# Decoder block on one core: turning x1 by blocks on VectorE in part one, and loading it turned in part two

### What is the reference?

```python
x = _layernorm(x + attn(x))           # causal, one head of 512, ALiBi slope
x = _layernorm(x + xattn(ctx, ctx, x, mask))   # 16 heads of 32, 154 keys
x = _layernorm(x + ffn(x))
# attn:  scores = (x @ W_qk) @ x.T / sqrt(512) + (kpos - qpos) * slope; softmax over kpos <= qpos; @ (x @ W_v.T)
# xattn: q = x @ Wq.T; softmax(q k.T / sqrt(32)) v per head; @ Wo.T
# ffn:   V = x @ Wv.T + bv; gate scores r = V @ Wg.T + bg and c = norms of Wp V, both normalised over 8 experts;
#        top 2 experts; hidden silu(V @ W1[e].T + b1) with 32 units each; out = V + sum_e w_e (h_e @ W2[e].T + b2)
```

### What was edited?

Part one gets three more steps for each tile, two tiles behind. `xt` turns x1 on VectorE, in one `transpose` instruction that turns each 32 x 32 block within itself; `xh` takes the high half on ScalarE; `xl` the low half on VectorE, in place. GpSimd's queue stores both halves (256 KB each, in pieces of 512 bytes) to DRAM. Part two loads both halves of a group's turned x1 with eight DMAs, which put the blocks in their places; the row form of x1 is loaded only as the residual. The `x1T` steps on TensorE, ScalarE and VectorE are gone, and so is the tile that they read. `SCHEDULE` has a new order: `gate` and `x2T` steps are moved, and the loads of SyncE (`res`, `keys`, `values`, `rows`) are steps of the same list. In `norm`, GpSimd copies the ends of the rows before it spreads the inverse sums instead of after. The first matmul operand read from `x1T` now has 16 pieces of 32 columns at a stride.

```diff
                 turned = [*vs[0], step("qT", i + 1)]
-                steps += weighted(i - 1, ([step("exps", i), *splits, step("q", i + 1)], turned, [], vs[1]))
+                steps += weighted(i - 1, ([step("exps", i), *splits, step("q", i + 1), *turn(i - 2)],
+                                          [*turned, *high(i - 2)], [], [*vs[1], *low(i - 2)]))
             else:
                 ahead = [[step("xT", j, ahead=True)] if more else [] for j in range(LEAD)]
-                steps += weighted(i - 1, ([step("exps", i), step("v", i), *ahead[0]], ahead[1], ahead[2], []))
+                steps += weighted(i - 1, ([step("exps", i), step("v", i), *ahead[0], *turn(i - 2)],
+                                          [*ahead[1], *high(i - 2)], [*ahead[2], *low(i - 2)], []))
         if more:
             between = [[step(name, 0, ahead=True)] for name in ("q", "qT", "v")] + [[]]
         else:
             between = [[], [step("w", 0)], [step("w", 1)], [step("w", 2), step("w", 3)]]
-        between[1].insert(0, step("x1", NT - 2))
-        between[3].insert(0, step("x1", NT - 1))
+        between[1] = [step("x1", NT - 2), *turn(NT - 2), *between[1]]
+        between[2] = [*high(NT - 2), *between[2], *low(NT - 2)]
+        between[3] = [step("x1", NT - 1), *turn(NT - 1), *between[3], *high(NT - 1), *low(NT - 1)]
...
+        x1T_out = [split(f"x1T{i}", [P, 4, C, Q]) for i in range(2)]
...
+                        if i > 1:
+                            pool.wait_ge(x1t_ready, b * NT + i - 1)
...
+                    for j in [i - 2] * (i > 1) + [i - 1] * (i == NT):
+                        pool.wait_ge(x1T_ready, b * NT + j + 1)
+                        for part in range(2):
+                            pool.dma_start(x1T_d[part][bass.ds(b * (NT // 4) + j // 4, 1), :, j % 4].rearrange("g j p n -> p (g j) n"),
+                                           x1T_out[j % 2][part][:].bitcast(F32).rearrange("p j c n -> p j (c n)")) \
+                                .then_inc(x1T_stored[j % 2], 16)
...
+                    elif what == "xh":
+                        act.wait_ge(x1t_ready, b * NT + i + 1)
+                        high, low = x1T_out[i % 2]
+                        act.activation(high[:], low[:].bitcast(F32), ACT.Copy).then_inc(x1T_hi_ready, 1)
...
+                    elif what == "xt":
+                        dve.wait_ge(x1_ready, b * NT + i + 1)
+                        dve.wait_ge(x1T_stored[i % 2], 32 * (b * (NT // 2) + i // 2) + 16)
+                        turned = x1T_out[i % 2][1][:].bitcast(F32)
+                        dve.transpose(turned.rearrange("p j c n -> p c j n"),
+                                      r[:].rearrange("p (c j n) -> p c j n", c=C, j=4)).then_inc(x1t_ready, 1)
+                    elif what == "xl":
+                        dve.wait_ge(x1T_hi_ready, b * NT + i + 1)
+                        high, low = x1T_out[i % 2]
+                        dve.tensor_tensor(low[:], low[:].bitcast(F32), high[:].bitcast(F32),
+                                          ALU.subtract).then_inc(x1T_ready, 1)
                 assert chain.n in (0, chain.per_pass)
...
     SCHEDULE = """
-        pT.0.0 pT.0.1 xq.3 norm.1 qe.3 ranks pT.0.2 scores.2 x1T.0 wo.0 gate_exp exps.2.0 wa.0 wo.1 exps.2.1 wa.1 split.0
-        pT.1.0 pT.1.1 wo.2 norm.2 weigh x1T.1 pT.1.2 x2.0 scores.3 x1T.2 wa.2 wo.3 x2.1 exps.3.0 inv.0 pv.0 wa.3 exps.3.1 om.0 oT.0
-        pT.2.0 pT.2.1 yv.0 norm.3 hT.0 pT.2.2 x2.2 scores.4 x1T.3 yw.0 ye.0 xq.0 x2.3 exps.4.0 qe.0 exps.4.1 split.1
-        pT.3.0 pT.3.1 yv.1 norm.4 ys.0 hT.1 pT.3.2 scores.5 x2T.0 yw.1 ye.1 y.0 inv.1 pv.1 exps.5.0 exps.5.1 om.1 oT.1
-        pT.4.0 pT.4.1 yv.2 norm.5 ys.1 hT.2 pT.4.2 scores.6 x2T.1 yw.2 ye.2 y.1 gate.0 exps.6.0 ga.0 exps.6.1
-        pT.5.0 pT.5.1 yv.3 norm.6 ys.2 hT.3 pT.5.2 scores.7 x2T.2 yw.3 ye.3 y.2 inv.2 pv.2 exps.7.0 exps.7.1 om.2 oT.2 split.2
-        pT.6.0 pT.6.1 gate.1 norm.7 ys.3 x2T.3 ga.1 pT.6.2 scores.0 xq.1 qe.1 y.3 gate.2 exps.0.0 ga.2 exps.0.1 split.3
+        pT.0.0 pT.0.1 xq.3 norm.1 qe.3 ranks pT.0.2 scores.2 values wo.0 gate_exp exps.2.0 wa.0 wo.1 exps.2.1 wa.1 split.0
+        pT.1.0 pT.1.1 wo.2 norm.2 res.0 weigh pT.1.2 rows x2.0 scores.3 wa.2 wo.3 x2.1 exps.3.0 inv.0 pv.0 wa.3 exps.3.1 om.0 oT.0
+        pT.2.0 pT.2.1 yv.0 norm.3 res.1 pT.2.2 x2.2 hT.0 scores.4 x2T.0 yw.0 ye.0 x2.3 exps.4.0 exps.4.1 split.1
+        pT.3.0 pT.3.1 gate.0 norm.4 ga.0 res.2 ys.0 yv.1 pT.3.2 hT.1 scores.5 x2T.1 yw.1 ye.1 y.0 inv.1 pv.1 exps.5.0 exps.5.1 om.1 oT.1
+        pT.4.0 pT.4.1 yv.2 norm.5 res.3 ys.1 hT.2 pT.4.2 scores.6 x2T.2 yw.2 ye.2 y.1 gate.1 exps.6.0 ga.1 exps.6.1
+        pT.5.0 pT.5.1 yv.3 norm.6 ys.2 hT.3 pT.5.2 scores.7 x2T.3 yw.3 ye.3 y.2 inv.2 pv.2 exps.7.0 exps.7.1 om.2 oT.2 split.2
+        pT.6.0 pT.6.1 keys xq.0 norm.7 qe.0 ys.3 pT.6.2 scores.0 xq.1 qe.1 y.3 gate.2 exps.0.0 ga.2 exps.0.1 split.3
         pT.7.0 pT.7.1 gate.3 norm.0 ga.3 pT.7.2 scores.1 tanh xq.2 moments exps.1.0 silu qe.2 inv.3 pv.3 exps.1.1 om.3 oT.3
     """
...
-    TRANSPOSES = ("x1T", "pT", "x2T", "hT", "inv")
-    SPLIT = ("x1T", "x2T", "hT")
+    TRANSPOSES = ("pT", "x2T", "hT", "inv")
+    SPLIT = ("x2T", "hT")
...
-        x1 = sb("x1", [P, T, D])
         x1_res = [sb(f"x1_res{i}", [P, D]) for i in range(2)]
-        x1T = split("x1T", [P, C, TR])
+        x1T = split("x1T", [P, T * 4, C, Q])
...
 
-            def load_x1(g):
-                sp.dma_start(x1[:], x1_d[bass.ds(g * T, T)].rearrange("t p n -> p t n")).then_inc(x1_in, 16)
+            def load_x1T(g):
+                for part in range(2):
+                    tiles = x1T_d[part][bass.ds(g, 1)].rearrange("g j t (a k) n -> j k (g t a) n", a=4)
+                    for j in range(4):
+                        sp.dma_start(x1T[part][Q * j:Q * j + Q].bitcast(F32).rearrange("k m c n -> k m (c n)"), tiles[j]) \
+                          .then_inc(x1T_in, 16)
...
-            def body(a, first=False, more=2):
-                if not first:
-                    for t in range(T):
-                        sp.wait_ge(mo_a_ready, (a - 1) * T + t + 1)
-                        if t < 2:
-                            load_residual(a - 1, t + 2)
-                        else:
-                            load_residual(a, t - 2)
-                if more > 0:
-                    sp.wait_ge(s_out, a * NH + NH)
-                    load_keys(a + 1)
-                if more > 1:
-                    sp.wait_ge(s_full, a * NH + NH + 1)
-                    load_x1(a + 2)
-                if more > 0:
-                    sp.wait_ge(oT_ready, a * C + C)
-                    load_values(a + 1)
-
-            load_x1(0)
+            def body(kind, q, a, m, f, i):
+                for what, *numbers in PLANS[kind]:
+                    at = numbers[0] if numbers else 0
+                    if what == "res":
+                        sp.wait_ge(mo_a_ready, m * T + at + 1)
+                        if at < 2:
+                            load_residual(m, at + 2)
+                        elif a is not None:
+                            load_residual(a, at - 2)
+                    elif what == "keys" and q is not None:
+                        sp.wait_ge(s_out, a * NH + NH)
+                        load_keys(q)
+                    elif what == "rows" and q is not None:
+                        sp.wait_ge(q_out, q * C)
+                        load_x1T(q)
+                    elif what == "values" and kind != "QAW":
+                        sp.wait_ge(out_ready, a * C)
+                        load_values(a)
...
                     if what == "norm":
                         g = q if t == 0 else a
                         k = t % 2
+                        pool.wait_ge(exp_done, g * (EXPS * NH) + EXPS * (t + 1))
+                        pool.tensor_tensor(probs_end[k][:, :, 0:CREM], probs[k][:, :, P:CTX],
+                                           ones[:].unsqueeze(2).broadcast_to([P, HALF, CREM]),
+                                           ALU.mult).then_inc(probs_ready, 1)
                         pool.wait_ge(inv_ready, g * NH + t + 1)
                         wide = [P, 2, 4, Q]
                         sums = inv_sum[:, t % 4, :].rearrange("p (t r) -> p t r", t=2)
                         pool.tensor_tensor(inv_wide[:, t % 4], sums.unsqueeze(3).broadcast_to(wide),
                                            ones[:].unsqueeze(2).unsqueeze(3).broadcast_to(wide), ALU.mult) \
                             .then_inc(inv_spread, 1)
-                        pool.tensor_tensor(probs_end[k][:, :, 0:CREM], probs[k][:, :, P:CTX],
-                                           ones[:].unsqueeze(2).broadcast_to([P, HALF, CREM]),
-                                           ALU.mult).then_inc(probs_ready, 1)
...
-                    if what == "x1T":
+                    if what == "xq":
                         if at == 0:
-                            pe.wait_ge(x1_in, 16 * (q + 1))
```

(67 more changed lines are left out.)

### What did one profiled run look like?

The page is one execution under the profiler, slowest core; times in us unless marked ns, Lnnn a source line. Parts: engine busy times, 40 slices in busy tenths (PEclk is TensorE's granted clock), DMA queues, the critical chain, the costliest instruction groups (busy, mean ns, idle before and its releaser), DMA issues.

```text
span 2777.9 us, 46482 instructions
## 1 busy us (share of the span) xinstructions
PE 2567.4 (92%) x14504; PEld 2035.0 (73%) x14504; DVE 1334.2 (48%) x4703; ACT 1232.0 (44%) x3555; POOL 664.6 (24%) x1142
## 2 busy tenths in 40 slices
PE   8999999999999999997679999999999999999986
PEld 4788878888878888885456777777777677776765
DVE  1433344333433343333346655666566665666654
ACT  1321232212322222221566666666766666766641
POOL 2110001100110011101123333334433343333432
PEclk9999999999999999998789999999999999999998
DMA  3210012000210021003011111111111111101100
GB/s 139 99 46 31 23 53 70 31 23 31 73 42 31 23 70 41 32 27 113 24 44 45 49 47 40 46 55 51 44 49 40 52 55 48 51 31 55 40 24 31
DMA packets 59861, 133.44 MB, mean 48 GB/s; under 512 B 7586, under 2 KB 10787, under 8 KB 59684
## 3 DMA queue, kind: packets, MB, share of 16 engines
q1 hardware_dynamic: 43172, 77.01, 9.0%
q0 software_dynamic: 16512, 54.38, 5.6%
HBM read 93.78 MB, written 37.59 MB: 47 GB/s over the span
## 4 chain that ended last, share of the span: by engine, by line
PE 29%; DVE 10%; ACT 8%; issue 5%; POOL 1%; DMA 0%; DVEq 0%; SPq 0%; ACTq 0%; POOLq 0%
PE p_mmp L56 6%; PE p_mmp L58 6%; PE p_mmp L57 6%; ACT post_probs L1199 5%; PE p_trp L1052 3%; DVE post_probs L1279 2%; PE p_trp L1098 2%; PE p_scores L1085 2%; PE p_mmp L1122 2%; PE p_mmp L1120 2%; ACT post_hT_hi L1169 1%; DVE post_x1T_lo L1260 1%; DVE post_x L1301 1%; DVE post_hT_lo L1260 1%; ACT post_pT L1185 1%
## 5 line engine op out<-in xcount | busy, mean ns | idle before, releaser
L1199 ACT ACTIVATE post_probs<-post_probs,post_shift 128x154 f32<-128x154 f32 x1024 | 418.6, 412 | 113.0 <-DVE post_shift L1282 104.9
L538 ACT ACTIVATE attn_pT_hi<-a_trp 128x512 fp32r<-128x512 f32 (+3 forms) x160 | 85.0, 532 | 549.0 <-PE a_trp L465 549.0
L1279 DVE CUSTOM_DVE_ANT_0 post_probs<-p_scores,post_mask_row 128x154 f32<-128x154 f32 x1024 | 253.6, 313 | 57.1 <-PE p_scores L1085 52.4
L56 PE MATMUL scores<-attn_xT_hi,attn_qT_lo 128*128 128x512 f32 (+3 forms) x640 | 230.2, 360 | 7.5 <-issue 5.0
L58 PE MATMUL scores<-attn_xT_hi,attn_qT_hi 128*128 128x512 f32 (+3 forms) x640 | 230.5, 360 | 0.0
L57 PE MATMUL scores<-attn_xT_lo,attn_qT_hi 128*128 128x512 f32 (+3 forms) x640 | 230.1, 360 | 0.0
L56 PE MATMUL a_mmp<-attn_v_hi,attn_pT_lo 128*128 128x512 f32 x544 | 222.6, 409 | 1.8 <-DVE attn_pT_lo L605 1.8
L58 PE MATMUL a_mmp<-attn_v_hi,attn_pT_hi 128*128 128x512 f32 x544 | 213.3, 392 | 0.0
L57 PE MATMUL a_mmp<-attn_v_lo,attn_pT_hi 128*128 128x512 f32 x544 | 212.2, 390 | 0.0
L613 DVE CUSTOM_DVE_ANT_0 attn_probs<-scores,attn_alibi 128x512 f32<-128x512 f32 (+3 forms) x160 | 97.9, 612 | 225.0 <-PE scores L58 222.1
L1199 ACT ACTIVATION_READ_ACCUMULATOR post_probs<-post_probs,post_shift 128x1 f32 x1024 | 192.5, 188 | 0.0
(11 more groups left out here) (229 smaller groups left out, 6415.8 us busy)
## 6 DMA issues: line engine op xcount, KB each, us to landing
attn_x_in<-xT_tiles_in SPq DMA_DIRECT2D x64, 256.0 KB, 2.7
attn_res<-x_rows_in POOLq DMA_DIRECT2D x64, 256.0 KB, 2.9
x<-attn_res POOLq DMA_DIRECT2D x64, 256.0 KB, 2.4
post_x<-x SPq DMA_DIRECT2D x16, 1024.0 KB, 5.2
post_x_res<-x SPq DMA_DIRECT2D x64, 256.0 KB, 2.6
result<-post_y POOLq DMA_DIRECT2D x64, 256.0 KB, 2.4
post_kT<-ctx_kT SPq DMA_DIRECT2D x16, 308.0 KB, 3.5
post_vm<-ctx_vm SPq DMA_DIRECT2D x16, 256.0 KB, 2.9
```

What stands on the lines that cost most here:

```text
L56: pe.matmul(out, ll, rh, start=start, stop=False, skip_group_check=skip)
L538: act.activation(pT[m % 2][0][:, 0:w], trp[bank_of("tr", kind, key)][:, 0:w], ACT.Copy) \
L1199: act.activation(head, head, ACT.Exp, bias=shift[:, at % 2, j:j + 1], scale=float(DH) ** -0.5, accum_out=row_sum[:, at % 2, j:j + 1]).then ...
L1279: dve.tensor_tensor_reduce(probs[n % 2][:, j, :], scores[:, j % 4, at:at + CTX], mask_row[:], 1.0, CUT, ALU.add, ALU.max, row_max[:, j:j + ...
```

### What were the times without the change?

| | before |
|---|---|
| median of 3 executions, us | 2782.22 (2781.67 to 2793.65) |
| profiled execution, us | 2779.43 |
| its span, us | 2777.9 |
| mean granted TensorE clock | 0.975 of full speed |
| TensorE matmul (PE) busy, us | 2567.4 (92%) |
| VectorE (DVE) busy, us | 1334.2 (48%) |
| ScalarE (ACT) busy, us | 1232.0 (44%) |
| GpSimd (POOL) busy, us | 664.6 (24%) |

### Did it help?

The kernel now needs 1.9% more time.

The changed kernel takes 2837.43 us (median; 2835.88 to 2841.53), the kernel before 2784.76 us beside it: 1.0187 times as long, 95% interval 1.0164 to 1.021. It is 53 us slower. The profiled execution has a span of 2840.0 us and a mean granted clock of 0.958, against 0.975 before.

A forecast was written before the change was run, and what follows sets the result against it. TensorE was taken to bound both parts. A gain of 103 us at most, less 21 us of returning waits and 13 us of costs in part one and where part two starts, gave 2710 us, range 2665 to 2755.

The forecast's parts named there:

- TensorE sets the pace in both parts: Both parts: TensorE bounds the time, busy 591.55 of 600 us in part one, 934.12 of 1000 us in part two.
- The turns of x1 and TensorE's waits on their low half go: Part two: 50.9 us of TensorE waits and 31.4 us of transposes vanish per 1000 us, 103 us at most overall.
- A third of the removed waits: Part two: 21 us of the 103 us gain was allowed to return as TensorE waits elsewhere.
- the ring: Part two: two banks used in rotation, named as one place where waits could reappear; no separate size given.
- the forecast's terms: Part two: removed TensorE waits, 50.9 us, and x1 transposes, 31.4 us, per 1000 us, less the waits expected to return.
- Part one costs 10 us: Part one: an added turn, copy and subtraction delay TensorE by 0.1 to 0.2 us per tile, 10 us over 64 tiles.
- the seam: Where part two starts: one more turn, split, store and larger load replace four turns, about 3 us lost.
- The way to a slower kernel: Part one: turns several times 0.69 us delay low halves on VectorE; TensorE waits 128 us, about 2830 us; slower: chance 0.08.

### Why was the prediction wrong?

The forecast was 2710 us, 70 us faster; the kernel became 53 us slower (2837.43 us, 1.0187 times as long as before). The cause is one residual load per group. In SyncE's new order it stands behind the eight loads of turned x1. In the group that was read closely it is issued 7.5 us after the first residual load of its group (1964.28 and 1971.79), where with the eight loads moved behind it 1.8 us lie between the two (1999.12 and 2000.9): 5.7 us later. It lands 7.47 us after its issue, where residual loads take 2.7 us at the median once they stand in front. VectorE waits 6.05 us for it, TensorE does not get its PSUM bank, and works at half its clock for some 4 us behind the pause. Over 1000 us of part two (1500 to 2500 us) VectorE waits for such loads for 71.4 us, and in the kernel before for none. With nothing but these eight loads moved behind the residual loads, the kernel took 2733.97 us, 103.5 us less than the changed kernel and 1.8% less than the kernel before. With the residual loads issued by GpSimd instead, it took 2735.51 us; the eight loads then came earlier in the group as well.

Point by point, with sums over the same 1000 us of part two:

- *TensorE sets the pace in both parts.* Right. With the loads moved it is busy for 951.68 of 1000 us in part two, at a granted clock of 1.00.
- *The turns of x1 and TensorE's waits on their low half go, 82 us in 1000.* Right as to what goes: no wait on turned x1 is left in the stretch, and of the transposes of x1 and x2 only those of x2 remain.
- *A third of the removed waits, 21 us in all, come back, through the ring, VectorE or the loads.* This is the step that failed. The loads were named and never placed: the new order of SyncE's steps puts 2 MB in front of a residual that an addition soon needs. As built, TensorE is idle for 97.8 us in 1000, where 15.0 would be left of the 65.9 before without the 50.9 that went; 82.8 came instead of 17. Even with the eight loads moved behind the residual loads 33 came (48.3 against 15.0), twice what was assumed; of TensorE's waits that remain there, 23.1 us are on the same addition and 7.1 on the scores. A group of four tiles then gains 3.6 us (85.5 to 81.9), where the forecast's terms give 5.6, 2.9 of idle and 2.7 of busy time; the trace divides the 3.6 into 1.7 us of idle and 1.9 us of busy time.
- *Part one costs 10 us and the seam, where part two starts, 3.* Right in the sum, not in its parts. The changed part one in front of the old part two is 9 to 17 us slower (ratio 1.0046, 1.0032 to 1.0061). In the changed kernel the last turn of q in part one comes at 1255.1 instead of 1247.6 us, 7.5 us later; over the four traces with this part one the shift is 3.8 to 8.0 us, 0.06 to 0.13 us for each of 64 tiles. The first product of part two starts 13.3 us later (1330.94 against 1317.62), so the seam adds 5.8; by the first addition of a residual the lag is back at 7.2 us (1436.0 against 1428.8).
- *The way to a slower kernel is a slow turn ahead of the low halves on VectorE.* Wrong engine: the turn takes 0.70 us there, about as long as a subtraction (0.67 to 0.69). What made the kernel slower was found in the diff and not in the busy rows: SyncE's loop, where the four residual loads had stood together and the large load apart from them, was replaced by steps in one list with the large load between two small ones.

Two sentences of the Trainium skill bear on this. "DMA: Bandwidth & Descriptors", section "Queues, rings and completion order", says that within a ring the descriptors are consumed in order; the residual that landed in 7.47 us behind eight loads, and in 2.7 us at the median ahead of them, agrees. The same page of the Trainium skill, section "Issuing engines are not separate DMA queues", says that issuing from several engines only saves the time of the issuing sequencer, "which is usually small relative to the DMA itself". Here it was not small: the eight issues took 6.7 us, between the median landing times of the high halves (5.7) and the low halves (8.4). What a second queue is worth by itself no run here shows, as the eight loads came earlier in the run that had one.

What stays open: how the loss divides between the late issue and the slow landing was not tried. An estimate from the one chain: issued as late but landing in 2.7 us, the residual would have held VectorE for 1.3 of the 6.05 us (4.77 less, by which 7.47 exceeds 2.7); issued 5.7 us sooner but landing as slowly, for 0.4. By this estimate it took both together. Nor was it tried whether another place of the additions would take away the 23.1 us that remain, and why TensorE's busy time fell by 1.9 us a group and not by 2.7 is not known.

### What carries over to other kernels?

When a change makes a load larger or cuts it into more DMAs, write out the order of its issuing engine and ask of each small load behind it when its reader needs it. An engine without arithmetic can set the pace: its wait shows up two engines away, here as TensorE waiting for a VectorE addition. Put loads with a near deadline first and large prefetches behind them (worth 103.5 us here), or keep the two apart in time and queue (102 us).

### What did the runs show of the hardware?

- SyncE's issue of one DMA is not constant. A 256 KB residual load in rows of 2 KB took 0.33 us of it at the median; the same size in pieces of 512 bytes took 0.33 to 1.34 us in the chain, the last three of eight 1.1 to 1.3 us each.
- 256 KB in pieces of 512 bytes landed after 5.7 (high half) and 8.4 us (low half) at the median when eight were issued together.
- One `transpose` of 128 x 512 float32 on VectorE by 32 x 32 blocks, with a strided output, took 0.70 us, about as long as a subtraction of the same size (0.67 to 0.69).
- A moving operand in 16 pieces of 32 columns cost TensorE next to nothing: the matmuls on turned x1 took 398, 401 and 422 ns on average in the stretch of 1000 us, against 395, 396 and 420 with contiguous columns.
